# Five units' gate and up products ahead of the routing weights, the f1 factor per half, and the second turn of the weight ring loaded early

### What does this kernel compute?

```python
def _L0_cond_ref(x, t_emb, ...):              # attention block, then its second half:
    residual = x
    xm = expmap0(layer_norm(logmap0(x)) * (1 + sc_mlp) + sh_mlp)
    ff = plin(plin(xm, w_f1, b_f1), w_f2, b_f2)        # plin(x, w, b) = expmap0(logmap0(x) @ w + b)
    return mobius_add(residual, expmap0(g_mlp * logmap0(ff)))

def _gate(x, gate_w, gate_bias):              # 64 experts in 8 groups, 4 groups and 8 experts kept
    scores = sigmoid(x @ gate_w.T)
    sc = scores + gate_bias[None, :]
    group_scores = top_k(sc.reshape(T, G, E // G), 2)[0].sum(-1)
    _, gidx = top_k(group_scores, TG)
    masked = where(smask > 0, sc, -inf)
    _, tidx = top_k(masked, K)
    tw = take_along_axis(scores, tidx, axis=1)
    return (tidx, tw / (tw.sum(-1, keepdims=True) + 1e-20) * SCALE)

def _L0_ffn_ref(...):                         # x: 1024 tokens of 128
    tidx, tw = _gate(x, gate_w, gate_bias)
    w_dense = zeros((T, E)).at[arange(T)[:, None], tidx].add(tw)
    def body(acc, ws):                        # scanned over the 64 experts, F = 64
        wg, wu, wdn, cw = ws
        return (acc + cw[:, None] * ((silu(x @ wg) * (x @ wu)) @ wdn), None)
    return y + silu(x @ Ws_gate) * (x @ Ws_up) @ Ws_down

x = x + _L0_ffn_ref(_L0_cond_ref(x, cond, ...), ...)
x = x + _L1_ffn_ref(_L1_cond_ref(x, cond, ...), ...)   # low-rank adapter, then a quantized FFN
```

### What was edited?

Five units' gate and up products (in place of three) are issued before the routing weights are known; the first six units keep their products in six homes in `pexp` in place of PSUM, and VectorE makes the products of units 1 and 2 inside the routing chain. The transposes and spreadings of the routing weights are ordered anew between the first units, and one filler matmul stands before them in place of four. The four high parts of the weights and the copies of the adapter's products move up on ScalarE, which now copies each half of the transposed tokens and splits it before it goes to the next. Six filler matmuls stand before the transposes of the tokens. POOL's first low parts wait for products on VectorE, and the second turn of the ring is loaded as soon as a slot has been split, ahead of the store of the routing weights. The factor of the f1 and f2 step is made for each half of the tokens, with other rows between its links. The table that is loaded ahead on ScalarE is Sigmoid's in place of Tanh's.

```diff
     AHEAD = 2
+    EARLY = 5
+    HOMES = 6
...
-        def mixed_home(par, first):
-            return hb[:, par, :] if first else PS[:, 6 + par, :]
+        def unit_home(r, par):
+            if isinstance(r, int) and r < HOMES:
+                return pexp[:, r // 2, par * HALF:(par + 1) * HALF]
+            return PS[:, 6 + par, :]
...
-            sp.wait_ge(sem("cwT_ready"), 4)
+            for j in range(RING):
+                sp.wait_ge(sem("w_split"), j + 1)
+                pair_weights(sp, j, 2 * (RING + j))
+            sp.wait_ge(sem("cwT_ready"), 3)
             sp.dma_start(cw_dram[0:2 * RING, :], cwT[0:2 * RING, :]).then_inc(sem("cw_first"), 16)
...
             sp.wait_ge(sem("cw_stored"), 16)
-            with sp.Fori(0, PAIRS // RING - 1) as it:
+            for j in range(RING):
+                sp.wait_ge(sem("h_done"), 2 * (j + 1))
+                pair_mix(sp, j, 2 * (RING + j))
+            with sp.Fori(1, PAIRS // RING - 1) as it:
                 for j in range(RING):
...
             for j in range(RING):
+                if j > 0:
+                    pool.wait_ge(sem("t_done"), j)
                 split_low(j, j)
...
             for t in range(NT):
-                m = T.matmul(f2_of(t, 0, D + 1), uT[:, t * P:(t + 1) * P], fold0_g, start=True, stop=True)
-                if t in (2, 5, 7):
-                    m.then_inc(sem("f2_mm"), 1)
+                T.matmul(f2_of(t, 0, D + 1), uT[:, t * P:(t + 1) * P], fold0_g, start=True, stop=True)\
+                    .then_inc(sem("f2_mm"), 1)
...
+            pe.wait_ge(sem("wv_ready"), 4)
+            keep_clock(3, 6)
             for n in range(2):
...
-            for r in range(2, LAG):
-                if r % 2 == 0:
-                    pe.wait_ge(sem("w_split"), r // 2 + 1)
+            def first_gate_up(r):
+                pe.wait_ge(sem("w_split"), r // 2 + 1)
                 gate_up(r + 2, r % 2, r // 2 % WS)
-            def mixing(turn, experts):
-                for n in range(2):
-                    pe.wait_ge(sem("cw_ready"), 1)
-                    if turn > 0:
-                        pe.wait_ge(sem("cwT_ready"), 2 * turn - 1 + n)
-                    for t in range(HT):
-                        c = slice(t * P, (t + 1) * P)
-                        if experts is None:
-                            m = T.transpose(PS[0:NE, 6 + n, c], tmp[:, HT * n + t, 0:NE], ident[:, :])
-                        else:
-                            for i, e in enumerate(experts):
-                                m = T.matmul(PS[64 * i:64 * i + 64, 6 + n, c],
-                                             tmp[:, HT * n + t, e:e + 1].to_broadcast([P, 64]), ident[:, :],
-                                             start=True, stop=True)
-                    m.then_inc(sem("cwT_mm"), 1)
-            for _ in range(4):
-                T.matmul(PS[:, 7, :], ident[:, :], w_f1[:, :], start=True, stop=True)
-            mixing(0, (0, 1))
-            mixing(1, None)
-            for k in range(STEP):
-                if (k + LAG) % 2 == 0:
-                    pe.wait_ge(sem("w_split"), (k + LAG) // 2 + 1)
-                gate_up(k + LAG + 2, (k + LAG) % 2, (k + LAG) // 2 % WS)
-                down(k + 2, k % 4, k % 2, k // 2 % WS)
-                if k == 0:
-                    mixing(2, (2, 3))
+            def first_down(r):
+                down(r + 2, r % 4, r % 2, r // 2 % WS)
+            for r in range(2, EARLY):
+                first_gate_up(r)
+            def mixing(n, bank, experts):
+                for t in range(HT):
+                    c = slice(t * P, (t + 1) * P)
+                    for i, e in enumerate(experts):
+                        m = T.matmul(PS[64 * i:64 * i + 64, bank, c],
+                                     tmp[:, HT * n + t, e:e + 1].to_broadcast([P, 64]), ident[:, :],
+                                     start=True, stop=True)
+                m.then_inc(sem("cwT_mm"), 1)
+            def weights_transposed(n, bank):
+                for t in range(HT):
+                    m = T.transpose(PS[0:NE, bank, t * P:(t + 1) * P], tmp[:, HT * n + t, 0:NE], ident[:, :])
+                m.then_inc(sem("cwT_mm"), 1)
+            T.matmul(PS[:, 7, :], ident[:, :], w_f1[:, :], start=True, stop=True)
+            pe.wait_ge(sem("cw_ready"), 1)
+            mixing(0, 6, (0, 1))
+            weights_transposed(0, 7)
+            pe.wait_ge(sem("silu_done"), EARLY + 2)
+            weights_transposed(1, 0)
+            pe.wait_ge(sem("cwT_ready"), 1)
+            mixing(1, 6, (0, 1))
+            first_gate_up(5)
+            first_down(0)
+            pe.wait_ge(sem("cwT_ready"), 2)
+            mixing(0, 7, (2, 3))
+            first_down(1)
+            pe.wait_ge(sem("cwT_ready"), 4)
+            mixing(1, 6, (2, 3))
+            first_gate_up(6)
+            first_down(2)
+            first_down(3)
+            for r in range(4, STEP):
+                first_gate_up(r + LAG)
+                first_down(r)
             with pe.Fori(1, UNITS // STEP - 1) as it:
...
                 .then_inc(sem("lowT_ready"), 1)
-            A.activation(table_scratch[:, :], magic_neg[:, :], ACT.Tanh)
+            A.activation(table_scratch[:, :], magic_neg[:, :], ACT.Sigmoid)
             for n in range(2):
...
                 gated_sums(1, n)
-            angles(1)
-            scaled(1)
-            for j in range(AHEAD):
+            def first_high(j):
...
                 A.activation(eff[:, :, :], PS[:, 4:8, i * P:(i + 1) * P], ACT.Copy).then_inc(sem("eff_copied"), 1)
+            first_high(0)
+            angles(1)
+            for j in range(1, RING):
+                first_high(j)
+            scaled(1)
             for n in range(2):
                 copy_out(hT[:, n * HALF:(n + 1) * HALF], n, "hT_mm", n + 1, "hT_ready")
-            for n in range(2):
                 act.wait_ge(sem("hT_ready"), n + 1)
...
-            def split_high(p, nj, turn, wait_slot=True):
+            def split_high(p, nj, turn):
                 act.wait_ge(sem(f"w_loaded{nj}"), 48 * turn)
-                if wait_slot:
-                    act.wait_ge(sem("down_mm"), 2 * p)
+                act.wait_ge(sem("down_mm"), 2 * p)
                 A.activation(wsplit[:, nj, :, 0, :], ringw[:, nj, :, :], ACT.Copy).then_inc(sem("w_high"), 1)
-            def expert_units(it, first=False, last=False):
+            def expert_units(it, last=False):
...
                     j = k // 2
-                    if first and k == 2:
-                        silu_routed(2, 0)
-                        for n in range(2):
-                            mixing_copy(n, 1 + n, ringc[:, 0, :], P)
-                        high(0, 0, 0, wait_slot=False, first=True)
-                        for n in range(2):
-                            mixing_copy(n, 3 + n, cwT, NE)
-                        high(1, 1, 1, wait_slot=False, first=True)
-                        for n in range(2):
-                            mixing_copy(n, 5 + n, ringc[:, 1, :], P)
-                    else:
-                        silu_routed(STEP * it + k, k % 2)
-                    if not (first and k < 3):
-                        high(STEP * it + k - 1, (k - 1) % 2, (k - 1) % 4, wait_slot=not (first and k < 5))
+                    silu_routed(STEP * it + k, k % 2)
+                    high(STEP * it + k - 1, (k - 1) % 2, (k - 1) % 4)
                     if k % 2 == 1 and not (last and j >= RING - AHEAD):
-                        split_high(RING * it + j, (j + AHEAD) % RING, it + 1 + (j + AHEAD) // RING,
-                                   wait_slot=not (first and j < 2))
-            expert_units(0, first=True)
+                        split_high(RING * it + j, (j + AHEAD) % RING, it + 1 + (j + AHEAD) // RING)
+            def first_high_part(r):
+                high(r, r % 2, r % 4, wait_slot=r >= 4)
+            for r in range(EARLY):
+                silu_routed(r, r % 2)
+            mixing_copy(0, 6, 1, ringc[:, 0, :], P)
+            mixing_copy(0, 7, 2, cwT, NE)
+            mixing_copy(1, 0, 3, cwT, NE)
+            first_high_part(0)
+            mixing_copy(1, 6, 4, ringc[:, 0, :], P)
+            first_high_part(1)
+            silu_routed(5, 1)
+            mixing_copy(0, 7, 5, ringc[:, 1, :], P)
+            mixing_copy(1, 6, 6, ringc[:, 1, :], P)
+            first_high_part(2)
+            first_high_part(3)
+            silu_routed(6, 0)
+            split_high(2, 0, 2)
+            first_high_part(4)
+            silu_routed(7, 1)
+            first_high_part(5)
+            split_high(3, 1, 2)
+            first_high_part(6)
             with act.Fori(1, UNITS // STEP - 1) as it:
...
             step(V.tensor_tensor(f1s, PS[:, 7, 0:NT], st[:, 14, :], ALU.mult))
-            for t0, t1 in ((0, 3), (3, 6), (6, 8)):
-                dve.wait_ge(sem("f2_mm"), t0 // 3 + 1)
-                v = PS[:, F2_BANKS[t0 // 3], 0:3 * (D + 4)].rearrange("p (t n) -> p t n", n=D + 4)[:, 0:t1 - t0, D]
```

(144 more changed lines are left out.)

### What does the profiler show before the change?

The page is one execution under the profiler, slowest core; times in us unless marked ns, Lnnn a source line. Parts: engine busy times, 40 slices in busy tenths (PEclk is TensorE's granted clock), DMA queues, the critical chain, the costliest instruction groups (busy, mean ns, idle before and its releaser), DMA issues.

```text
span 354.6 us, 5660 instructions
## 1 busy us (share of the span) xinstructions
PE 307.6 (87%) x1600; PEld 223.3 (63%) x1600; DVE 283.7 (80%) x771; ACT 195.8 (55%) x362; POOL 62.9 (18%) x65
## 2 busy tenths in 40 slices
PE   4877989999799990499999999999999999896286
PEld 3644656654489790345777888888888888632136
DVE  4989944567799759679489999999999998669994
ACT  2322567878354107742556666666666666439742
POOL 6000529400000000201022322222222223000020
PEclk9986559999975566569999999999999999999599
DMA  5700000000810000000299998777776750000002
GB/s 144 185 11 2 0 0 2 3 0 3 289 38 3 0 0 2 0 0 2 80 209 198 200 205 188 189 173 179 174 168 163 167 138 1 0 0 0 1 2 59
DMA packets 34484, 28.17 MB, mean 79 GB/s; under 512 B 20947, under 2 KB 30175, under 8 KB 34336
## 3 DMA queue, kind: packets, MB, share of 16 engines
q1 hardware_dynamic: 34464, 27.93, 34.8%
HBM read 27.13 MB, written 0.79 MB: 79 GB/s over the span
## 4 chain that ended last, share of the span: by engine, by line
PE 55%; DVE 27%; issue 9%; ACT 6%; DMA 1%; POOLq 1%; POOL 1%; DVEq 0%; ACTq 0%
PE PS L698 34%; PE PS L535 4%; DVE pmax L1698 3%; PE PS L507 3%; PE PS L522 3%; PE PS L837 2%; PE PS L820 2%; ACT pexp L941 1%; ACT SQ L906 1%; DVE BIG L1366 1%; DMA xt<-in_x_dram 1%; DVE nh L1336 1%; DVE qkv L1757 1%; PE PS L681 1%; PE PS L688 1%
## 5 line engine op out<-in xcount | busy, mean ns | idle before, releaser
L698 PE MATMUL PS<-hTs,wsplit 128*128 128x512 f32 x384 | 99.3, 394 | 0.6 <-POOL wsplit L414 0.6
L698 PEld LDWEIGHTS PS<-hTs,wsplit 128*128 128x128 f32 x384 | 71.7, 188 | 19.4 <-POOL wsplit L414 2.0
L414 POOL TENSOR_TENSOR wsplit<-BIG,wsplit 128x384 fp32r<-128x384 f32 x32 | 32.5, 1017 | 160.7 <-ACT wsplit L1052 114.6
L1022 ACT ACTIVATE SQ<-PS 128x512 f32<-128x512 f32 (+1 forms) x66 | 39.5, 598 | 35.6 <-PE PS L698 33.0
L698 PE MATMUL PS<-qkT,wsplit 128*128 128x512 f32 x192 | 55.3, 397 | 1.0 <-DVE qkT L1660 1.0
L1584 DVE TENSOR_TENSOR PS<-SQ,PS 128x512 f32<-128x512 f32 x62 | 43.0, 693 | 11.1 <-PE PS L698 5.5
L1029 ACT ACTIVATE qkT<-PS 128x512 fp32r<-128x512 f32 x62 | 37.1, 599 | 15.0 <-DVE PS L1666 14.7
L1660 DVE TENSOR_TENSOR qkT<-PS,qkT 128x512 fp32r<-128x512 f32 x62 | 42.6, 687 | 2.5 <-ACT qkT L1029 0.7
L1666 DVE TENSOR_TENSOR PS<-PS,BIG 128x512 f32<-128x512 f32 x62 | 42.8, 690 | 0.0
L698 PEld LDWEIGHTS PS<-qkT,wsplit 128*128 128x128 f32 x192 | 35.9, 188 | 10.1 <-DVE qkT L1660 1.9
L941 ACT ACTIVATE pexp<-PS 128x1024 f32<-128x1024 f32 x32 | 31.0, 1022 | 8.6 <-PE PS L522 8.5
(11 more groups left out here) (341 smaller groups left out, 478.4 us busy)
## 6 DMA issues: line engine op xcount, KB each, us to landing
BIG<-cw_dram SPq DMA_DIRECT2D x60, 256.0 KB, 4.0
BIG<-in_L_cond_W_dram SPq DMA_DIRECT2D x1, 2048.0 KB, 8.8
BIG<-in_L_ffn_We_gate_dram SPq DMA_DIRECT2D x32, 64.0 KB, 3.5
BIG<-in_L_ffn_We_up_dram SPq DMA_DIRECT2D x32, 64.0 KB, 3.2
BIG<-in_L_ffn_We_down_dram SPq DMA_DIRECT2D x32, 64.0 KB, 3.0
xt<-in_x_dram SPq DMA_DIRECT2D x1, 512.0 KB, 4.0
w_ada<-in_L_cond_w_ada_dram SPq DMA_DIRECT2D x1, 384.0 KB, 3.8
w_f<-in_L_cond_w_f_dram SPq DMA_DIRECT2D x1, 256.0 KB, 3.8
```

What stands on the lines that cost most here:

```text
L414: G.tensor_tensor(wsplit[:, j, :, 1, :], ringw[:, j, :, :], wsplit[:, j, :, 0, :].bitcast(F32), ALU.subtract).then_inc(sem("w_split"), 1)
L698: m = T.matmul(dst, w[:, cw_, 0:n], x[:, cx, :], start=(start and i == 0), stop=(stop and i == 2), skip_group_check=skip)
L1022: A.activation(sil[0:m, par, :], PS[0:m, par, :], ACT.Silu).then_inc(sem("silu_done"), 1)
```

### How fast was the old version?

| | before |
|---|---|
| median of three runs | 357.21 us (356.82 to 357.47) |
| profiled execution, its own time | 356.38 us |
| span of the profile | 354.6 us |
| TensorE matmul busy | 307.6 us (87%) |
| VectorE busy | 283.7 us (80%) |
| ScalarE busy | 195.8 us (55%) |
| GpSimd busy | 62.9 us (18%) |
| mean granted TensorE clock | 0.88 |

### What was expected?

TensorE was taken to pace the expert loop (82.00 of 82 us busy), so gains lie before it. The ninth gate product 2.7 us earlier gave 357.2 - 2.7 = 354.5 us, range 352.5 to 357.0.

### Faster or slower?

The edit saved 0.54% of the run time.

The changed kernel takes 354.85 us (median of six runs, 354.40 to 356.28) against 357.32 us before (six runs, 356.82 to 357.47): 2.47 us less, a ratio of 0.9946 with a 95% interval of 0.9930 to 0.9963. Its profiled execution took 354.57 us, with a span of 352.5 us and a mean granted clock of 0.893.

The account below looks back on a forecast made before the run.

Parts of the forecast that it names:

- The front: Before the routing: fillers bring full clock before 146, transposed copy comes earlier, sigmoid starts near 150, not 152.42: 2.4 us.
- The factor per half: On VectorE, the two f1 factors cost as much issue as they hide; 0.3 us of loss booked.
- The routing weights: In the routing chain: weights about 0.8 us earlier than 167.77, with five units' products done instead of three.
- The two more products in this chain: On VectorE inside the routing chain: two more products of 0.68 us.
- The start of the units: Before the expert loop: ninth gate product near 181.8, not 184.48, same five down products done: 2.7 us earlier.
- No wait for weights at the ninth gate product: At the ninth unit's gate product: no wait for weights; before, it stood behind 0.64 us for POOL's split.
- The forecast's way to a slower kernel: Early units: fewer fillers, half clock, five to six us of mixing and first units at double price; about 359; slower 0.13.

### Why the prediction came true, and where its terms were off

The forecast was 354.5 us, from 352.5 to 357.0, and faster; 354.85 was measured. The main cause is the front: six filler products before the transposes of the tokens, which bring TensorE to full clock 12.6 us earlier, and ScalarE free for the copies behind them, with the sigmoid's table already loaded. Put into the kernel before by themselves, these parts gave 354.51 us, ratio 0.9922 (0.9892 to 0.9953); the whole change gave 0.9946 (0.9930 to 0.9963). Taken out of the changed kernel, they put the time back to 356.51 us and the ninth gate product to 184.47 us, where it stood before (184.48).

**The front, forecast as 2.4 us less 0.3 for making the f1 factor in two halves.** The sigmoid started 2.13 us earlier, as the forecast's terms sum to (2.1). Full clock came at 144.2 (forecast: before 146), and the routing products took 2.06 us (forecast 1.9, before 3.67). From the first transpose to the sigmoid the kernel needed 5.98 us before, 5.51 with ScalarE's new order alone, 3.58 with the fillers too. The clock is thus four fifths of it. No run took the earlier load of the sigmoid's table by itself. Before, this load ran for 1.28 us, and ScalarE then still waited 0.84 us for TensorE, so it cost nothing; in the changed kernel ScalarE is done with the tokens only 0.54 us ahead of the sigmoid:

```profile
150.30 1.28 ACT L1017 ACT_TABLE_LOAD   x1
```

```profile
149.12 0.63 ACT L1048 ACTIVATE hTs<-uT 128x512 fp32r<-128x512 f32 x1
```

An estimate from these rows: left there, the load would have put the sigmoid off by some 0.7 us, so a part of the clock's gain hangs on the table. The factor per half is a loss, as forecast: from the first operation of the f1 sum (128.63 in both traces) to the final addition VectorE takes 16.62 us before and 16.83 after, 0.21 us more.

**The routing weights, forecast 0.8 us earlier.** This step failed: they came 0.40 us earlier. From the sigmoid to the last multiplication of the weights it took 15.43 us before and 17.15 after. The two more products in this chain cost about 0.93 us (it takes 16.36 us with the collision below removed), even less than the 1.36 booked. What was not booked is a collision: POOL's second low part, now released by the first shared product, starts at 155.36, just ahead of a 128x64 addition of the routing chain that reads both inputs from SBUF; the addition took 1.07 us where it takes 0.27 alone. With that low part sent right behind the first one the addition took 0.28 us and the kernel 353.76 us. The Trainium skill, page "SBUF — State Buffer", section "Who interferes with whom", says that a VectorE instruction with two SBUF inputs contends with a GpSimd instruction that reads SBUF, and that the order of issue decides which of the two blocks. By that rule the addition, which started second, cannot end before POOL's operation, and the trace agrees: POOL's ends at 156.37, the addition at 156.49.

**The start of the units, forecast as 2.7 us in all.** The ninth gate product started 2.23 us earlier by the traces (forecast 181.8, measured 182.25); the miss of 0.45 us is the 0.40 us by which the weights fell short. From weights to that product it is 14.81 us against 16.63, so 1.82 us less; the forecast had 1.9, put down to five units' products done in place of three and to weights that are there in time. But this is the price of the early units won back, not a gain on top. With the front alone, and three units ahead, this stretch is already down to 15.79 us; the early units and the early ring add 0.98 us, and the two products in the chain cost 0.93. The two stretches sum to 32.03 us with the front alone (16.24 and 15.79) and to 31.96 in the changed kernel (17.15 and 14.81). Each of the two kernels has one operation in the routing chain stretched by 0.8 us beside a low part of POOL, at different places, so this compares like with like. The forecast thus credited to the early units what the front brings by itself, and that its sum came near is in this part luck.

**No wait for weights at the ninth gate product (0.64 us before), by the early load of the ring's second turn.** It held, yet the size was not the 0.64 us of the row. With the ring late and all else kept, the kernel took 356.64 us in place of 354.97, and the stretch from weights to the ninth gate product 1.21 us more, since the late weights held up what ScalarE had behind their split, for 1.38 us, and not the gate product alone. With only three units ahead the late ring cost nothing there: the front alone had no such wait. So the early ring is what makes five early units break even.

**The forecast's way to a slower kernel, half clock between the early units (about 359 us), did not happen.** TensorE was idle for 1.23 us at 157, and again between early units, with three of the four fillers ahead of the mixing gone; the granted clock stayed at 1.00 from 145 to the end of the loop.

What stays open is the 0.1 to 0.4% (ratio 0.9975, 0.9959 to 0.9990) that the changed kernel without its front still had over the kernel before. The two traces cannot show it: they are of executions of 356.36 and 356.38 us, with the ninth gate product at the same place, while the kernel before had a median of 357.09 us in those runs and spread from 354.30 to 358.65.

### What carries over to other kernels?

Where a chain of small dependent products follows an idle stretch of the matmul engine, filler products in that stretch can be worth more than moving real work: here they gave 1.9 us of 2.4. They are not quite free: in the five traces with fillers full clock came between 143.1 and 144.9 us, and the transposes behind them started 1.19 to 1.52 us after VectorE began the final addition, against 1.19 without fillers. Work pulled ahead of a serial chain is paid for in the chain when the same engine does both; count both stretches, landmark to landmark, before you call it a gain. When an engine off the path gets a new trigger, look at what the critical engine does in that very microsecond, and when loads move later, at the in-order queue that meets them first.

### What did the runs show of the hardware?

Two operations of 0.2 to 0.3 us on VectorE were stretched by 0.8 us where they started just behind a low part of POOL: the 128x64 addition (1.07, 1.08 us) and a 128x96 comparison (1.03 us in place of 0.21). Not every operation was: those that replace the maxima just behind POOL's low part at 158.25 took 0.15 us each in the changed kernel, as before without POOL beside them. The search for maxima that ran beside POOL at 161.07 to 162.09 took 1.11 us in the changed kernel, and 1.10 with the front alone, without POOL beside it. ScalarE's Tanh (at 142.56) and Sigmoid (at 150.29) ran behind one table load that was asked for by Sigmoid; with Tanh's load first, Sigmoid brought another of 1.28 us. The Trainium skill, page "ScalarE: Activation LUTs", section "Table sets: the hidden batching unit", lists tanh in the set of sigmoid, and the trace agrees: no load stands between the two.
